# Attention scores on 32-row tiles of TensorE, with the maxima subtracted by VectorE, in a transformer layer on eight cores

## The chip, the cores and the metric

The kernel runs on all 8 cores of one Trainium2 chip. Each core takes 4 of the 32 sequences of 256 tokens and writes its own part of the result; the cores don't talk to each other. The metric is the device time in microseconds of the slowest core.

## The reference

A layer norm without weights feeds two branches whose results are added to the input: attention with 16 heads of dimension 8 and rotary positions, and a mixture of experts. All inputs are float32.

```python
xn = _layernorm(x, axis=-1)
q = _apply_rope((xn @ Wq.T + bq).reshape(B, L, 16, 8), cos, sin)
k = _apply_rope((xn @ Wk.T + bk).reshape(B, L, 16, 8), cos, sin)
v = (xn @ Wv.T + bv).reshape(B, L, 16, 8)
scores = einsum('bqhd,bkhd->bhqk', q, k) / sqrt(8)
attn = softmax(scores, axis=-1)
out = einsum('bhqk,bkhd->bqhd', attn, v).reshape(B, L, D) @ Wo.T + bo
...
# 32 experts of inner width 64, top 4 of the best 2 of 4 groups, and a shared one
hidden_vals = silu(einsum('th,eih->tei', tokens, gate_w)) * einsum('th,eih->tei', tokens, up_w)
mixed = (sel * topk_w[:, :, None]).sum(1)
x = x + attention(xn) + mixed + shared
```

## The kernel before

**Precision.** Products that need float32 accuracy are made of three matmuls on operands split into two rounded parts (`product`, L448 to 452; the split is one pass of ScalarE and one subtraction of VectorE or GpSimd). For queries and keys the three products are stacked in the contraction instead: a head of dimension 8 becomes 24 rows (`PARTS` = 3).

**Experts.** The 1024 tokens of a core are two halves of 512. For each half there are 17 expert steps (the shared expert and 16 pairs), 34 in all, numbered m. In each, TensorE makes `gate` and `up` (three matmuls of 512 columns each, into banks GB and UB), ScalarE the tanh (L726), VectorE two products (`gated`, L1014, and `times_up`, L1020), GpSimd the product with the routing weights (`weighted`, L829), ScalarE and GpSimd the split (`round_h`, L734; `rest_h`, L833), and TensorE `down`, three steps later, adding up in bank YB. The routing weights of each pair come from memory, spread over partitions (`spread`, on SyncE's queue, two slots).

**Attention.** A unit is 4 heads of one sequence; there are 16 units. Queries and keys are turned by the rotary tables, written to memory and read back with the heads' rows in place (`spill_out`, `load_q`, `load_k`). The keys of a unit's four heads lie stacked in 96 rows. For the queries each head has a copy of its own, in which the 72 rows of the other heads are zero; GpSimd clears half of that tile at the start, and one DMA of 1.5 MB inside SBUF (L400) copies the zeros to the other half. So a matmul over 96 rows gives one head's scores.

For each unit:
- `maxima`, in four quarters h (one head each): two matmuls of 256 columns with the queries on the partitions of the result (L519), and one maximum along the free axis on VectorE (L984) into MX.
- `turn_max`: TensorE transposes the unit's 8 columns of maxima into bank MB (L554); ScalarE negates them (L686), and a DMA writes them as row 96 of the query tile (L703). The keys have ones in row 96.
- `scores`, in four quarters of one key block and two heads: one matmul of 97 rows and 512 columns (L532), with the keys on the partitions of the result. So the exponent has its maximum subtracted in the matmul.
- `exponentials` on ScalarE (L712), 512 columns each.
- `values`: four matmuls on 32-column tiles for a pair of quarters (L548), once in two quarters; each appears as two instructions.
After two units their result is kept (L719), transposed (`turn_out`), divided by its last column (L990, L993), transposed back and projected (L565, L570), and added to the rows (L1009).

**Order.** All engines walk through one list of steps s, written out by hand. A step is a quarter unit of attention and a half expert step: `half(s)` gives q, and an even q is the `gate` of expert q/2, an odd one its `up`. `FIRST_HALVES` puts the first four half steps beside the start, and from `PAUSE` = 6 they run on. Scores follow maxima `BACK` = 8 steps later, values `PVLAG` = 2 after that. `turns_at(s)` lists what passes through bank MB (routing weights "w", "max", "out", "back", "wo", "y"); `misc_done` and `misc_used` count these in order. The routing of the second half of the tokens, ten parts of small operations on VectorE (`route(1, part)`), goes in every second step from 6 on. `WARM_STEPS` adds small matmuls that keep TensorE at work. SyncE's queue issues its DMAs in the order of its own walk through the steps.

## Time and profile before

| | us |
|---|---|
| median of 3 runs | 212.19 |
| lowest and highest run | 209.57 to 213.38 |
| profiled execution, span of the slowest core (core 1) | 209.8 |
| profiled execution, spans of the eight cores | 204.0 to 209.8 |

The span goes from a core's first to its last instruction; for the profiled execution no other time is on the page, and the span of its slowest core is 2.4 below the median of the runs. The profile is of core 1. Its mean granted TensorE clock is 0.922 of full speed. A row of a timeline has the start, the duration, the engine, the line, the operation, what is written and read, the shape and how many were merged; a matmul's duration reaches from its start until its result has landed, so the distance of two starts, not the duration, is what one costs in a stream.

### The profile page before, as it was taken

The numbers are of one execution on the slowest core, as the hardware profiler recorded it, in microseconds if no ns is written. First come the engines' busy times: TensorE is split into PE (matmuls) and PEld (weight loads), VectorE is DVE, ScalarE is ACT, GpSimd is POOL, SyncE is SP. The second block draws the span as 40 slices with busy tenths as digits, with TensorE's granted clock in tenths as the row PEclk, the third lists the DMA queues.
The fourth block names the chain that finished last, engine by engine and source line by source line (L and its number), as shares of the span: only waits on it lengthen the run. The fifth ranks groups of instructions, "written<-read, shape, count | busy, mean of one in ns | idle before, by whom it ended". The sixth has DMA issues, their size and how long they took to land.

```text
span 209.8 us, 3991 instructions; the slowest of 8 cores (204.0 to 209.8 us)
## 1 busy us (share of the span) xinstructions
PE 169.4 (81%) x974; PEld 124.2 (59%) x974; DVE 144.4 (69%) x326; ACT 101.4 (48%) x202; POOL 116.1 (55%) x95
## 2 busy tenths in 40 slices
PE   0069991804969699978859999999999999999993
PEld 0067980703958366745637776676677667766642
DVE  3567999602497988899995566766676766772542
ACT  0056660310024636733734766566657467457561
POOL 8233493542066667853967694465566556647600
PEclk9999997665596969999988999999999999999997
DMA  3882822413793329379150304313241431421001
GB/s 99 214 320 82 245 64 99 159 64 88 170 179 86 96 100 248 125 233 195 48 138 4 101 13 105 94 32 93 64 100 54 102 76 29 103 75 27 5 0 50
DMA packets 14166, 21.90 MB, mean 104 GB/s; under 512 B 1568, under 2 KB 6944, under 8 KB 14048
## 3 DMA queue, kind: packets, MB, share of 16 engines
q1 hardware_dynamic: 13072, 20.96, 36.7%
q10 hardware_dynamic: 1072, 0.69, 1.3%
q8 instruction: 9, 0.15, 0.3%
q14 instruction: 13, 0.11, 0.2%
HBM read 16.19 MB, written 3.80 MB: 95 GB/s over the span
## 4 chain that ended last, share of the span: by engine, by line
PE 61%; DVE 12%; DMA 11%; issue 8%; SPq 4%; ACT 1%; POOL 1%; DVEq 0%; ACTq 0%; POOLq 0%
PE bank L450 11%; PE bank L451 10%; PE bank L452 10%; PE bank L519 10%; PE bank L548 7%; DMA spill<-qk 6%; PE bank L532 6%; SPq L340 4%; DMA x_all<-x 3%; DVE MX L984 3%; DMA QM<-spill 2%; PE bank L560 1%; DVE chain L1014 1%; PE bank L446 1%; PE bank L570 1%
## 5 line engine op out<-in xcount | busy, mean ns | idle before, releaser
L829 POOL TENSOR_TENSOR chain<-chain,WB 128x512 f32<-128x512 f32 x31 | 40.0, 1290 | 47.6 <-DVE chain L1020 38.1
L984 DVE TENSOR_REDUCE MX<-bank 128x2 f32<-128x512 f32 x64 | 43.8, 687 | 24.0 <-PE bank L519 23.6
L712 ACT ACTIVATE PT<-bank 128x512 f32<-128x512 f32 x64 | 38.1, 595 | 26.1 <-PE bank L532 26.1
L519 PE MATMUL bank<-KS,QM 96*128 96x256 f32 x128 | 30.8, 327 | 19.1 <-DVE MX L984 10.1
L519 PEld LDWEIGHTS bank<-KS,QM 96*128 96x128 f32 x128 | 24.0, 211 | 34.2 <-issue 31.0
L833 POOL TENSOR_TENSOR h<-chain,h 128x512 fp32r<-128x512 f32 x32 | 41.3, 1290 | 2.3 <-ACT h L734 2.3
L1014 DVE SCALAR_TENSOR_TENSOR chain<-chain,bank 128x512 f32<-128x512 f32 x34 | 23.2, 683 | 21.0 <-ACT chain L726 21.0
L726 ACT ACTIVATE chain<-bank 128x512 f32<-128x512 f32 x34 | 20.3, 598 | 27.6 <-PE bank L452 27.3
L450 PE MATMUL bank<-xs,wm 128*128 128x512 f32 x68 | 28.6, 421 | 4.9 <-DVE chain L1014 4.9
L451 PE MATMUL bank<-xs,wm 128*128 128x512 f32 x68 | 27.9, 410 | 0.0
L452 PE MATMUL bank<-xs,wm 128*128 128x512 f32 x68 | 27.8, 410 | 0.0
L532 PE MATMUL bank<-QM,KS 97*128 97x512 f32 x64 | 26.0, 406 | 0.0
L1020 DVE SCALAR_TENSOR_TENSOR chain<-chain,bank 128x512 f32<-128x512 f32 x34 | 23.2, 683 | 3.1 <-PE bank L452 2.4
L446 PE MATMUL bank<-tab 128*128 128x128 f32 x76 | 13.5, 352 | 10.8 <-DMA tab<-table 10.8
L734 ACT ACTIVATE h<-chain 128x512 fp32r<-128x512 f32 x34 | 21.2, 623 | 0.0
L548 PE MATMUL bank<-PT,V 128*32 128x256 f32 x256 | 20.4, 391 | 0.0
L446 PEld LDWEIGHTS bank<-tab 128*128 128x128 f32 x76 | 13.3, 265 | 11.1 <-issue 10.7
L450 PEld LDWEIGHTS bank<-xs,wm 128*128 128x128 f32 x68 | 13.5, 198 | 6.7 <-issue 6.6
L808 POOL TENSOR_TENSOR wm<-stage,wm 128x384 fp32r<-128x384 f32 x12 | 12.1, 1012 | 8.4 <-ACT wm L657 8.2
L450 PE MATMUL bank<-h,wm 128*128 128x512 f32 x34 | 15.8, 466 | 0.2 <-DVE h L1035 0.2
L452 PEld LDWEIGHTS bank<-xs,wm 128*128 128x128 f32 x68 | 13.5, 198 | 3.2
L532 PEld LDWEIGHTS bank<-QM,KS 97*128 97x128 f32 x64 | 12.4, 194 | 3.3 <-issue 0.4
(111 smaller groups left out, 247.3 us busy)
## 6 DMA issues: line engine op xcount, KB each, us to landing
WB<-wide SPq DMA_DIRECT2D x32, 256.0 KB, 4.3
spill<-qk SPq DMA_DIRECT2D x12, 256.0 KB
stage<-moe_w SPq DMA_DIRECT2D x2, 1152.0 KB, 11.8
QM<-QM SPq DMA_DIRECT2D x1, 1536.0 KB, 10.8
KS<-spill SPq DMA_DIRECT2D x4, 384.0 KB, 9.3
QM<-spill SPq DMA_DIRECT2D x16, 96.0 KB
WB<-moe_w SPq DMA_DIRECT2D x1, 960.0 KB, 13.2
y<-x_all SPq DMA_DIRECT2D x4, 128.0 KB, 1.9
```

The lines of the kernel that those rows point to most:

```text
L446: pe.matmul(MB[:, 0:P], ident, ident, start=True, stop=True)
L450: pe.matmul(out, w1, x1, start=start, stop=False)
L451: pe.matmul(out, w2, x1, start=False, stop=False)
L452: return pe.matmul(out, w1, x2, start=False, stop=stop)
L519: last = pe.matmul(bank_of_max(s)[:, q * L:(q + 1) * L], QM[0:STACK, u % QM_SLOTS, h, q * P:(q + 1) * P], KS[b][0:STACK, g, :], start=True ...
L532: pe.matmul(SB[k % 2][:, :], KS[b][0:LMROW + 1, g, kb * P:(kb + 1) * P], QM[0:LMROW + 1, u % QM_SLOTS, 2 * hp:2 * hp + 2, :].rearrange("p ...
L548: last = pe.matmul(PVB[32 * j:32 * j + 32, (g % 2) * L:(g % 2 + 1) * L], V[:, b * QB + kb, GH * g + j, :], PT[:, k % 4, e * L:(e + 1) * L] ...
L712: act.activation(PT[:, k % 4, :], SB[k % 2][:, :], ACT.Exp, scale=1.0 / float(np.sqrt(np.float32(HD)))).then_inc(p_done, 1)
L829: pool.tensor_tensor(chain[:, m % CHAIN, :], chain[:, m % CHAIN, :], WB[:, w % WIDE_SLOTS, r % 2, :], ALU.mult).then_inc(c_done, 1)
L833: pool.tensor_tensor(h2[:, m % 2, :], chain[:, m % CHAIN, :], raw(h1[:, m % 2, :]), ALU.subtract).then_inc(h2_done, 1)
L984: v.tensor_reduce(MX[:, u % 2, h, :], bank_of_max(s)[:, :].rearrange("p (q c) -> p q c", q=QB), AX.X, ALU.max).then_inc(mx_used, 1)
L1014: v.scalar_tensor_tensor(ch, ch, 1.0, GB[:, :], ALU.add, ALU.mult).then_inc(a_done, 1)
```

## The change

- **Tiles.** The query tile QS and the key tile KS hold each head's 24 rows at partitions 0, 32, 64 or 96 of their own, for all four sequences, with no rows of zeros to pick a head. A matmul reads 24 or 25 partitions of one such quadrant. QS is cleared and KS set to one by GpSimd at the start; the DMA copy of zeros and those of the row of ones are gone. Row 24 of each quadrant is the row of ones and maxima.
- **Half units.** A step is now a pair of heads and a whole expert step: `attention(s)` makes the maxima of half unit s and the scores of half unit s - 3, alternating matmul by matmul. Since 3 is odd the two always use different pairs of quadrants. Each of the four matmuls of a block writes a bank of its own.
- **Maxima.** One maximum over both heads' banks (128 x 1024) writes into MX at columns 32h + 24, zeros elsewhere; two full transposes turn MX, and VectorE subtracts the result from QS (`shift_queries`), which leaves all rows but 24 as they are. ScalarE's negation and its DMA are gone.
- **Banks.** MB, for all turns, is now the first of the two banks of the maxima. So each turn waits for the maximum of its step, and `attention` waits until every earlier turn was read. The order of small things in a step changes with it: `gate`, `down`, first turn, `up`, further turns, `values`.
- **Exponentials** take both banks of scores at once (1024 columns). `values` takes a whole unit at a time.
- **Loads.** The keys come in four DMAs a sequence; the queries of all sequences have their own place and no longer wait for scores.
- **Start.** The first two expert steps are at steps -2 and -1, the next from step 3 on; steps 0 to 2 hold maxima alone, with 6 warming matmuls each (into YB).

```diff
-BACK = 8
-PVLAG = 2
-FIRST_HALVES = {-3: 0, -2: 1, -1: 2, 2: 3}
-PAUSE = 6
+LAG = 3
+VLAG = 4
+FIRST_HALVES = {-2: 0, -1: 1}
+PAUSE = 3
-WARM_STEPS = {4: 6, 8: 6}
+WARM_STEPS = {0: 6, 1: 6, 2: 6}
-ROUTE_STEP = 6
+ROUTE_STEP = 3
...
+        if s % 2 == 1 and 0 <= s // 2 < AU:
+            uses.append(("max", s // 2))
+        c, r = divmod(s - 2 * VLAG, 4)
+        if r == 0 and 0 <= c < AU // 2:
             uses.append(("out", c))
...
+        GB, UB, MXB, SB, PVB, YB, MB = bank[0], bank[1], bank[2:4], bank[4:6], bank[6], bank[7], bank[2]
...
-            sp.dma_start(raw(QM[0:STACK, GROUPS:QM_SLOTS]), raw(QM[0:STACK, 0:GROUPS])).then_inc(qm_copied, 16)
             spill_out(0, 0)
             spill_out(0, 1)
             load_k(0)
-            load_q(0, range(GH))
+            load_q(0)
...
+            def attention(s):
+
+                n = s - LAG
+                if 0 <= s < HALVES:
...
+                    wait(pe, mx_used, s)
+                    wait(pe, misc_used, max([misc[use] + 1 for use in misc if step_of[use] < s], default=0))
+                if 0 <= n < HALVES:
...
+                    pe.wait_ge(misc_used, misc["max", nu] + 1)
+                    wait(pe, p_done, n)
+                for block in range(2):
+                    if 0 <= s < HALVES:
+                        for e in range(2):
+                            r = QUAD * (2 * pair + e)
+                            last = pe.matmul(MXB[e][:, block * L:(block + 1) * L], QS[r:r + ROWS, u, block * P:(block + 1) * P],
+                                             KS[r:r + ROWS, b, g, :], start=True, stop=True)
+                        if block:
+                            last.then_inc(mx_done, 1)
+                    if 0 <= n < HALVES:
+                        for e in range(2):
+                            r = QUAD * (2 * npair + e)
+                            last = pe.matmul(SB[e][:, block * L:(block + 1) * L], KS[r:r + ROWS + 1, nb, ng, block * P:(block + 1) * P],
+                                             QS[r:r + ROWS + 1, nu, :], start=True, stop=True)
+                        if block:
+                            last.then_inc(s_done, 1)
...
             def turn_max(u):
-                pe.wait_ge(mx_used, 4 * (u + 1))
-                return pe.transpose(MB[0:GH * QB, 0:P], MX[:, u % 2].rearrange("p h q -> p (h q)"), ident)
+                pe.wait_ge(mx_used, 2 * (u + 1))
+                for q in range(QB):
+                    last = pe.transpose(MB[:, q * P:(q + 1) * P], MX[:, q, :], ident)
+                return last
...
+                act.activation(PT[:, 2 * pair:2 * pair + 2, :], psum[:, 4:6, :], ACT.Exp,
...
+            pool.memset(raw(QS[:, :, :]).rearrange("p u c -> p (u c)"), 0.0).then_inc(qs_clear, 1)
+            pool.memset(raw(KS[:, :, :, :]).rearrange("p b g c -> p (b g c)"), 1.0).then_inc(ks_ones, 1)
...
+                v.tensor_reduce(columns[:, 2 * pair:2 * pair + 2, :, ROWS], psum[:, 2:4, :].rearrange("p e (q c) -> p e q c", q=QB),
+                                AX.X, ALU.max).then_inc(mx_used, 1)
+
+            def shift_queries(u):
+                v.wait_ge(misc_done, misc["max", u] + 1)
+                v.tensor_tensor(QS[:, u, :], raw(QS[:, u, :]), MB[:, 0:L], ALU.subtract).then_inc(misc_used, 1)
```

TensorE's queue in the stretch that it sets, before, from the `up` of one expert step through the next `gate` and `down`: L450 to L452 are a product of experts (`wm` its weights, `xs` the tokens, `h` the hidden values), L519 maxima, L532 scores, L548 values.

```order
L450 MATMUL bank<-xs,wm 128x512
L451 MATMUL bank<-xs,wm 128x512
L452 MATMUL bank<-xs,wm 128x512
L532 MATMUL bank<-QM,KS 128x512
L548 MATMUL bank<-PT,V 32x256 x4
L519 MATMUL bank<-KS,QM 128x256 x2
L450 MATMUL bank<-xs,wm 128x512
L451 MATMUL bank<-xs,wm 128x512
L452 MATMUL bank<-xs,wm 128x512
L532 MATMUL bank<-QM,KS 128x512
```

The same place after: L427 to L429 are the experts' product, L532 values, L510 maxima, L517 scores.

```order
L427 MATMUL psum<-xs,wm 128x512
L428 MATMUL psum<-xs,wm 128x512
L429 MATMUL psum<-xs,wm 128x512
L532 MATMUL psum<-PT,V 32x256 x8
L510 MATMUL psum<-KS,QS 128x256 x2
L517 MATMUL psum<-QS,KS 128x256 x2
L510 MATMUL psum<-KS,QS 128x256 x2
L517 MATMUL psum<-QS,KS 128x256 x2
L427 MATMUL psum<-xs,wm 128x512
L428 MATMUL psum<-xs,wm 128x512
L429 MATMUL psum<-xs,wm 128x512
```

The scores left their place between `gate` and `down` and stand among the maxima, between `up` and `gate`, in matmuls of half the columns; the value matmuls of a whole unit stand in one group of eight.

VectorE's queue in the same stretch, before: L984 is a maximum, L1014 `gated`, L1020 `times_up`.

```order
L984 TENSOR_REDUCE MX<-bank 128x2 [waits mx_done,misc_done]
L1014 SCALAR_TENSOR_TENSOR chain<-chain,bank 128x512 [waits t_done]
L984 TENSOR_REDUCE MX<-bank 128x2 [waits mx_done]
L1020 SCALAR_TENSOR_TENSOR chain<-chain,bank 128x512 [waits u_done,a_done]
L984 TENSOR_REDUCE MX<-bank 128x2 [waits mx_done]
L1014 SCALAR_TENSOR_TENSOR chain<-chain,bank 128x512 [waits t_done]
```

The same place after, an odd step and the even one behind it: L951 is the maximum, L956 the subtraction from the queries, L986 `gated`, L992 `times_up`.

```order
L951 TENSOR_REDUCE MX<-psum 128x2x2 [waits mx_done]
L956 TENSOR_TENSOR QS<-QS,psum 128x256 [waits misc_done]
L986 SCALAR_TENSOR_TENSOR chain<-chain,psum 128x512 [waits t_done]
L992 SCALAR_TENSOR_TENSOR chain<-chain,psum 128x512 [waits u_done,a_done]
L951 TENSOR_REDUCE MX<-psum 128x2x2 [waits mx_done]
L986 SCALAR_TENSOR_TENSOR chain<-chain,psum 128x512 [waits t_done]
```

The two maxima of a step became one, and in every odd step the subtraction stands between it and `gated`, behind TensorE's transposes (`misc_done`).

## Rows read from the trace of the kernel before

**Rows 1.** Page, part 2: busy tenths in 40 slices of 5.2 us.

```profile
PE   0069991804969699978859999999999999999993
DVE  3567999602497988899995566766676766772542
```

**Rows 2.** Stretches of core 1: length, busy us by engine (instructions), clock, DMA.

```profile
49.40:65.10 15.70, 13.09 (x60) 11.32 (x61) 11.17 (x32) 2.85 (x7) 5.19 (x5) 0.72 0.62 135
65.10:107.30 42.20, 35.51 (x199) 24.59 (x198) 38.67 (x82) 23.22 (x50) 29.05 (x25) 0.93 0.52 145
107.30:197.60 90.30, 88.77 (x542) 63.01 (x543) 59.17 (x100) 54.10 (x110) 56.84 (x47) 0.98 0.27 68
197.60:209.80 12.20, 8.05 (x54) 4.43 (x52) 5.03 (x9) 4.97 (x9) 0.74 (x1) 0.91 0.07 21
```

**Rows 3.** Waits of VectorE between 57 and 110: total us, times, longest.

```profile
DVE MX L984 <- PE bank L519: 4.3, 9, 1.9
```

**Rows 4.** Timeline of TensorE around one group of values.

```profile
190.98 0.39 PE L452 MATMUL bank<-xs,wm 128*128 128x512 f32 x1
191.21 0.39 PE L532 MATMUL bank<-QM,KS 97*128 97x512 f32 x1
191.53 0.64 PE L548 MATMUL bank<-PT,V 128*32 128x256 f32 x8
192.10 0.50 PE L450 MATMUL bank<-xs,wm 128*128 128x512 f32 x1
192.44 0.40 PE L451 MATMUL bank<-xs,wm 128*128 128x512 f32 x1
```

**Rows 5.** Timeline of TensorE, a pair of maxima and what follows.

```profile
112.21 0.40 PE L519 MATMUL bank<-KS,QM 96*128 96x256 f32 x2
112.44 0.40 PE L450 MATMUL bank<-xs,wm 128*128 128x512 f32 x1
```

**Rows 6.** Timeline of TensorE, two of 24 matmuls of 160 columns in a stream.

```profile
22.73 0.28 PE L450 MATMUL bank<-wa,xs 128*128 128x160 f32 x1
22.84 0.28 PE L451 MATMUL bank<-wa,xs 128*128 128x160 f32 x1
```

**Rows 7.** Groups of instructions by form: count, busy us, mean ns, idle before.

```profile
L984 DVE TENSOR_REDUCE MX<-bank 128x2 f32<-128x512 f32 x64 | 43.8, 687 | 24.0 <-PE bank L519 23.6
L519 PE MATMUL bank<-KS,QM 96*128 96x256 f32 x128 | 30.8, 327 | 19.1 <-DVE MX L984 10.1 <-DMA QM<-spill 9.0
L548 PE MATMUL bank<-PT,V 128*32 128x256 f32 x256 | 20.4, 391 | 0.0
L1009 DVE TENSOR_TENSOR x_all<-bank,x_all 128x256 f32<-128x256 f32 x4 | 1.7, 420 | 0.2 <-PE bank L570 0.2
```

**Rows 8.** Timeline of VectorE from the first routing part on.

```profile
58.98 1.30 DVE L946 TENSOR_SCALAR sc<-sc 128x64 f32<-128x64 f32 x2
...
61.35 0.67 DVE L1014 SCALAR_TENSOR_TENSOR chain<-chain,bank 128x512 f32<-128x512 f32 x1
61.95 0.68 DVE L984 TENSOR_REDUCE MX<-bank 128x2 f32<-128x512 f32 x1
62.55 0.67 DVE L1020 SCALAR_TENSOR_TENSOR chain<-chain,bank 128x512 f32<-128x512 f32 x1
...
64.03 1.18 DVE L915 MAX8 top<-sfc 128x8 f32<-128x8 f32 x16
```

**Rows 9.** Chain that ended last: start, us, what.

```profile
32.69 13.47 DMA spill<-qk
...
47.97 3.51 DMA QM<-spill
```

**Rows 10.** Stretches as in rows 2, for the DMA share at the end.

```profile
20.00:26.00 6.00, 6.00 (x40) 5.34 (x39) 5.25 (x9) 3.35 (x7) 3.25 (x3) 1.00 0.93 255
28.00:40.00 12.00, 7.05 (x42) 6.51 (x41) 11.57 (x47) 2.63 (x5) 5.63 (x5) 0.73 0.26 91
```

**Rows 11.** Timeline of TensorE, a group of 6 warming matmuls.

```profile
53.88 2.76 PE L446 MATMUL bank<-tab 128*128 128x128 f32 x12
```

**Rows 12.** Timeline at the end: the last `up` and the last stores.

```profile
197.62 0.40 PE L450 MATMUL bank<-xs,wm 128*128 128x512 f32 x1
206.93 1.08 SPq L387 DMA_DIRECT2D y<-x_all  x2
```

More of the change, by code:

```diff
@@ L279, in program @@
         mx_used = sem("mx_used")
-        m_in = [sem(f"m_in{n}") for n in range(2)]
         s_done = sem("s_done")
@@ L621, in _ @@
             for s in STEPS:
[L622 removed]
+                m = expert(s)
                 if s in WARM_STEPS:
[L625 removed]
                     warm(WARM_STEPS[s])
[L627 to L645 removed]
+                attention(s)
+                if 0 <= m < MU:
+                    gate(m)
+                if s < 0:
+                    warm(WARM_ROUTING[s - STEPS.start])
+                if 0 <= m - DOWN_LAG < MU:
+                    down(m - DOWN_LAG)
+                uses = turns_at(s)
+                for use in uses[:1]:
+                    turn(use, TURNS[use[0]], s)
+                if 0 <= m < MU:
+                    up(m)
+                for use in uses[1:]:
+                    turn(use, TURNS[use[0]], s)
+                u, r = divmod(s - VLAG, 2)
+                if r == 0 and 0 <= u < AU:
+                    values(u)
         @block.scalar
```

320 lines of the change are left out of this document (128 added, 192 removed).

## The prediction

> **What bounds the kernel now.** I read the slices of the page first, then the table of stretches, then the timelines of TensorE and VectorE inside them. The slices show two regimes after the prologue: VectorE near its limit in the middle, TensorE full from there to the end [rows 1]. I cut the span where three instructions start: the `gated` of expert step 3 (65.1), the `gated` of expert step 11 (107.3), the `up` of the last expert, 33 (197.6) [rows 2].
> - 49.4 to 65.1: the first maxima wait for queries that come back through memory; the clock is mostly low.
> - 65.1 to 107.3: VectorE is busy 38.7 of 42.2 us. It routes the second half of the tokens besides its steady work: 5.27 us for each of 8 expert steps.
> - 107.3 to 197.6: TensorE is busy 88.8 of 90.3 us, VectorE only 59.2 and ScalarE 54.1. So these 22 steps, 4.10 us each, are worth exactly what the change takes off TensorE.
> - 197.6 to the end: a tail of hand-overs.
> Only the third stretch pays for TensorE time, at most 22 of the steps.
>
> **TensorE's step, before.** At full clock a 512-column matmul starts every 0.23 us [rows 4]; two of 256 columns take 0.23 together, 0.12 each [rows 5]. One step (an expert and half a unit) holds nine expert matmuls (2.09), four of maxima (0.47), two of scores (0.46), one group of values, and transposes. The value group sits on 32-column tiles. The scores ahead of it start at 191.21, so they are through at 191.44; the next matmul but one starts at 192.44, so the next began in effect at 192.21: 0.77 in all [rows 4]. Eight value matmuls lie within 0.64 while one alone lasts 0.39 [rows 7], so there are two rounds of 0.24 with four tiles side by side, and 0.29 of the 0.77 is the switch of tiling: 0.09 going in (191.44 to 191.53), 0.20 coming out. 2.09 + 0.93 + 0.77 = 3.79; transposes make up the rest of the 4.10.
>
> **After, the attention part.** Maxima and scores keep their columns: eight matmuls of 256 in each step, 0.94 in a row. They now stand on four different 32-row tiles and write four banks. I take them as two rounds of 0.12, 0.24 in all, since that is how the column tiles behave [rows 4]. What no row shows is whether a 128-column weight load into one row tile can run beside a load into another. From below: 0.24. From above: loads one after another. A stream of full loads with only 160 columns behind each runs at 0.11 per matmul, and 160 columns alone would be 0.07, so 0.11 is what a load takes when it cannot hide [rows 6]; eight are 0.88, the same as now. I take 0.24, because the value loads are the only tile loads in the trace and do not queue, and keep 0.88 as the other end.
> The Trainium skill (TensorEngine Tiling (Array Packing), Key Properties) says that different tiles load and multiply in parallel, and that a change of tiling mode drains the engine; for column tiles the trace agrees with both (0.24 a round, 0.29 a switch pair), for row tiles no run here shows it yet. The Trainium skill (TensorE: Matmul & The Clock Gate, Measured speedup vs the span model) has 3.07 times for four row tiles; as an estimate that makes 0.31 of the 0.94, 0.07 a step more than my value. The same page (The mechanism) says a load hides behind a running matmul only when their row groups differ; here full-row matmuls follow each other at 0.23 with a load each [rows 4], so the trace disagrees and there are no exposed loads to win back.
>
> **After, the rest of TensorE's step.** Each attention part is now fenced by switches. Per two steps there are five: one into values (0.09), four into 128-column work (0.20 each), 0.89; before, two value groups cost 0.58. The maxima's transpose becomes two of full size, +0.11 per two steps. Values keep their rounds. So per two steps 8.20 - 1.38 + 0.31 + 0.11 = 7.24, or 3.62 per step.
>
> **The waits that come with it.** The transposes share a bank with the maxima, so the next maxima wait for the reader of every turn. In an odd step the chain is: switch 0.2, maxima 0.24, landing 0.3 (a 256-column matmul lasts 0.33 [rows 7]), one maximum over 1024 elements, transposes 0.22 and landing 0.2, subtraction, hand-overs 0.15. The maximum over 512 is 687 ns with a spacing of 0.6 [rows 7, 8]; for 1024 I bound it by 1.1 and 1.37 and take 1.2. The subtraction of 128x256 is like the addition of L1009, 420 ns [rows 7]. Sum 2.9. TensorE has work for 2.96 beside it (switches, maxima, gate, down, transposes, up): a tie, so I charge 0.1 a step (0 to 0.35). What is queued behind the waiting subtraction on VectorE are `gated` and `times_up`; TensorE needs them one expert matmul group later, and VectorE has 2.9 us of work in 3.7. Two steps hold two turns (15 and 23): 1.5 together. The negation on ScalarE and its DMA of one row go; that path was not on the end.
>
> **The sum**, against the profiled execution's span of 209.8:
> - Third stretch: 22 x 3.72 + 1.5 = 83.3 against 90.3: -7.0. Ends: 22 x 3.55 = 78.1 (-12), and with 0.64 more a step (loads in a row) +7.1.
> - Routing stretch: VectorE sets it. One maximum over 1024 costs what two over 512 do. Four odd steps add a subtraction (0.45) and the wait for the transposes (0.65) in the middle of VectorE's queue: +4.4. VectorE loses 4.3 us waiting for maxima there now [rows 3]; I let half go: +2.0. Ends 0 and +4.4.
> - Start: the 1.5 MB copy of zeroed queries ran on all engines from 20 to 26 (0.93 share, 255 GB/s), the spill behind it on four of sixteen (0.26, 91 GB/s) [rows 10]; its last piece landed at 46.2, and the last queries at 51.5 [rows 9]. Without the copy I take 3.0 off (ends 1.5 and 4.5): maxima start at 48.6. The four loads of the keys in place of one lie before the wait for the spilled queries. Then the first steps are a chain with a new wait in each: maxima 0 to the first maximum 2.1; twelve warming matmuls in between (2.76 at low clock [rows 11]); maxima 1, maximum, transposes, subtraction at 6.8; the third warming group, maxima 2, maximum to about 10.2; step 3 with its transposes and subtraction to 12.6; the first routing part 2.4 (58.98 to 61.35 before), `gated` and `times_up` to 16.3, the maximum and the MAX8 row (1.2) to 18.5 [rows 8]. So `gated` 3 starts at 48.6 + 18.5 = 67.1 against 65.13: +2.0 (ends -1 and +5). The memset of the keys, which I count like that of the queries in before, lies on GpSimd at a time when that engine has nothing to work on yet.
> - Tail: from the last `up` 12.2 before [rows 12]. The last values now stand right behind that `up`, where four scores and two value groups followed; the chain down, keep, transpose, add, store I make 10.5: -1.7 (ends -3 and 0).
> Sum +2.0 + 2.0 - 7.0 - 1.7 = -4.7, a span of 205.1. The runs have a median of 212.19, 2.4 above the profiled span, and I keep that distance: 207.5 us. A measurement of this kernel tells about 2% (4.2 us) from no change, so the forecast lies just beyond it.
>
> **Rivals.**
> 1. Weight loads of row tiles go one after another (or the tiles are not concurrent at all). Place: each attention part of the third stretch; price 0.64 x 22 = 14.1; total 207.5 + 14.1 = 221.6, slower. It decides as soon as the part takes more than 0.24 + 4.7/22 = 0.45 us. For: the loads at 0.11 each [rows 6]. Against: the value tiles [rows 4]. Chance 0.17.
> 2. The hand-over chain replaces TensorE as the bound: a maximum of 1.37 and slower hand-overs cost 0.35 in odd steps and as much where other turns stand in even ones, 0.33 a step instead of 0.1. Total +5: 212.5, no change. For: the tie above. Against: VectorE's slack in the third stretch [rows 2]. Chance 0.2.
> 3. The start and the routing stretch cost nothing, as the finer waits of before disappear: 4 less, 203.5. Chance 0.05.
> Forecast as summed: 0.58.
>
> **How the numbers follow.** The forecast's own range is 202 to 212, from the bounds of start, routing and tail. The range of 8 in 10 is 201 to 219: it takes in rivals 2 and 3 and stops short of rival 1's centre. Faster by over 2%: 0.7 of the forecast and rival 3, 0.45. Within 2%: 0.3 of it and most of rival 2, 0.32. Slower: rival 1, a little of the others, 0.23.
>
> **What would show it.** In the profile after: eight attention matmuls in two rounds about 0.12 us apart (0.11 apart each would be rival 1); steps of 3.7 us in the last two thirds, with TensorE still over 93% busy there (below 90% is rival 2); a maximum of about 1.2 us; first maxima near 48.6; routing steps near 5.5. If the third stretch is short and the total is not, the start took the gain back. I am wrong in the main point if the third stretch shrinks by less than 3 us.

## The result: 4.0% slower, where a gain of 2% was forecast

The changed kernel takes 219.72 us (median of 4 runs, 218.58 to 220.1); the kernel before took 212.37 beside it (209.57 to 213.38). The ratio is 1.0398, 95% interval 1.031 to 1.0486. The profiled execution's spans are 212.2 to 217.0 us, the slowest core is 6. Some executions of a program on all cores come out longer whatever the kernel, with a lower clock on one die; the ratios leave them out, and the one profile of such an execution, that of e14_copy9, serves as a hint at most.

The four stretches of the prediction, in one profiled execution of each kernel. Each mark is the start of an instruction on VectorE (the first maximum and three of `gated`); its median over the eight cores is taken, and a stretch is the distance of two such medians. Taken on each core first, the median of a stretch can come out up to 0.9 us otherwise (before 89.2 and after 91.1 for the third), so differences below 1 us say little:

| | first maximum at | to `gated` 3 | to `gated` 11 | to `gated` 33 | to the end | end |
|---|---|---|---|---|---|---|
| before | 48.4 | 13.7 | 42.2 | 89.5 | 12.1 | 205.8 |
| after | 50.4 | 18.5 | 41.6 | 91.3 | 13.4 | 215.2 |
| difference | +2.0 | +4.8 | -0.6 | +1.8 | +1.3 | +9.4 |

Core 1, on which the rows of before were read, was late at the start there: its `gated` 3 stood at 65.1 [rows 2], the median of the cores is 62.1. In the profile after no core's is below 67.0. So what the forecast called +2.0 at the start is +6.8. In all, 14 us were missed between the marks, 8.8 of them in the third stretch.

Slices of the page of after, to be laid beside [rows 1]:

```profile
PE   0079794536568977969499979989969999999853
DVE  3464999712368598797977376776666876754622
```

The nines of TensorE in the second half are broken by eights, a seven and a six. The stretches of core 6 (first maxima, `gated` 3, `gated` 11, the last `up`, end), beside [rows 2]:

```profile
50.80:69.10 18.30, 13.42 (x69) 10.25 (x70) 10.58 (x29) 4.06 (x6) 5.43 (x5) 0.69 0.42 102
69.10:110.60 41.50, 33.33 (x220) 19.81 (x218) 33.59 (x78) 21.22 (x33) 26.46 (x24) 0.91 0.56 151
110.60:202.20 91.60, 83.48 (x600) 51.55 (x600) 60.59 (x89) 53.11 (x80) 57.60 (x48) 0.99 0.27 64
202.20:217.00 14.80, 8.47 (x47) 5.46 (x45) 5.27 (x10) 3.02 (x6) 1.99 (x2) 0.72 0.07 19
```

In the third stretch TensorE has 5.3 us less to do than before and idles 8.1 us, where it idled 1.5. No other engine is above 67%. So no engine is at its limit, and the time lies in hand-overs between engines. TensorE's timeline of one step and a half there, core 6 (an even step with a turn "back", then an odd one with a turn of maxima):

```profile
150.90 0.38 PE L510 MATMUL psum<-KS,QS 24*128 24x256 f32 x2 [0.19 <-issue]
150.90 0.39 PE L517 MATMUL psum<-QS,KS 25*128 25x256 f32 x2
151.09 0.30 PE L510 MATMUL psum<-KS,QS 24*128 24x256 f32 x2
151.12 0.28 PE L517 MATMUL psum<-QS,KS 25*128 25x256 f32 x2
151.34 0.50 PE L427 MATMUL psum<-xs,wm 128*128 128x512 f32 x1
...
152.61 0.40 PE L429 MATMUL psum<-h,wm 128*128 128x512 f32 x1
153.31 0.41 PE L551 MATMUL psum<-tab,ON 128*128 128x128 f32 x2 [0.31 <-DVE MX L951]
153.48 0.48 PE L427 MATMUL psum<-xs,wm 128*128 128x512 f32 x1
...
157.06 0.40 PE L429 MATMUL psum<-h,wm 128*128 128x512 f32 x1
157.55 0.41 PE L539 MATMUL psum<-tab,MX 128*128 128x128 f32 x2
```

The eight attention matmuls run as two rounds (150.90 and 151.09 to 151.12), four tiles side by side, loads included. From the first start to the last it is 0.24 over the stretch (5.26 us in 22 steps), and 0.22 more to the next `gate`. The second round mostly starts 0.22 behind the first, not the 0.12 of the forecast; but 0.46 to the `gate` is near what it had in sum, 0.24 for the rounds and 0.20 for the switch. Elsewhere time is lost: the turn starts 0.70 behind the last matmul of `down` at 152.61, where 0.23 is what such a matmul takes, since it waits for the maximum (L951); the attention part starts late too. The same view, grouped over the whole stretch (distances from the last matmul of one part to the first of the next, core 6):

| from, to | count | mean us | free |
|---|---|---|---|
| `down`, turn of maxima | 9 | 0.49 | 0.23 |
| `down`, turn "out" | 5 | 0.62 | 0.23 |
| `down`, turn "back" | 3 | 0.69 | 0.23 |
| `down`, projection "wo" | 3 | 0.55 | 0.23 |
| `down`, turn "w" | 1 | 0.63 | 0.23 |
| `up`, attention in even steps | 9 | 0.52 | 0.32 |
| turn y, attention | 1 | 1.74 | 0.32 |
| turn of maxima behind "w", attention | 1 | 1.31 | 0.32 |

("Free" is the distance where nothing is waited for: 0.32 is `up` to values, with a switch of tiling.) The excess is 7.0 us ahead of turns and 4.2 ahead of attention, 11.2 together. I had charged 3.7. The means of the other cores are within 0.03 us of these, but for one 1.16 in place of 1.31.

VectorE's timeline of core 1 shows where a turn's wait comes from:

```profile
150.79 0.42 DVE L956 TENSOR_TENSOR QS<-QS,psum 128x256 fp32r<-128x256 f32 x1 [0.87 <-PE psum L539]
151.13 0.68 DVE L986 SCALAR_TENSOR_TENSOR chain<-chain,psum 128x512 f32<-128x512 f32 x1
151.91 0.69 DVE L992 SCALAR_TENSOR_TENSOR chain<-chain,psum 128x512 f32<-128x512 f32 x1
152.52 1.22 DVE L951 TENSOR_REDUCE MX<-psum 128x4 f32<-128x1024 f32 x1
```

The subtraction waited 0.87 for the transposes and held up `gated` and `times_up`; the next maximum starts behind those at 152.52, 0.4 after its matmuls landed, and the next turn waits for it in an even step, where I had counted no chain. This is read from the timeline of one core; no run takes it apart.

### The profile page after: what moved, and what is told of

Same layout as the page of the kernel before. It is cut to its first block, busy times and chain, and to the rows that moved or that the text cites. A ratio compares the mean times of both kernels' runs of the same rounds, so it can differ in the third digit from the quotient of the medians.

```text
span 217.0 us, 3952 instructions; the slowest of 8 cores (212.2 to 217.0 us)
## 1 busy us (share of the span) xinstructions
PE 164.6 (76%) x1066; PEld 109.0 (50%) x1066; DVE 141.1 (65%) x310; ACT 97.7 (45%) x154; POOL 119.2 (55%) x96
## 4 chain that ended last, share of the span: by engine, by line
PE 39%; DMA 17%; DVE 16%; issue 11%; SPq 9%; POOL 3%; ACT 2%; DVEq 0%; ACTq 0%; POOLq 0%
PE psum L427 8%; DVE MX L951 7%; DMA woT<-wo_w 7%; PE psum L532 6%; DMA spill<-qk 6%; PE psum L429 6%; PE psum L428 6%; DVE chain L986 4%; PE psum L510 4%; SPq L343 3%; PE psum L539 3%; DMA WB<-wide 3%; PE psum L423 2%; PE psum L546 2%; DVE chain L992 1%
## 5 line engine op out<-in xcount | busy, mean ns | idle before, releaser
L686 ACT ACTIVATE PT<-psum 128x1024 f32<-128x1024 f32 x32 | 32.8, 1024 | 50.0 <-PE psum L517 50.0
L951 DVE TENSOR_REDUCE MX<-psum 128x4 f32<-128x1024 f32 x32 | 39.1, 1223 | 22.8 <-PE psum L510 22.8
L427 PE MATMUL psum<-xs,wm 128*128 128x512 f32 x68 | 34.0, 500 | 9.4 <-DVE chain L986 6.8
L992 DVE SCALAR_TENSOR_TENSOR chain<-chain,psum 128x512 f32<-128x512 f32 x34 | 23.4, 687 | 7.9 <-PE psum L429 5.1
L428 PE MATMUL psum<-xs,wm 128*128 128x512 f32 x68 | 28.5, 418 | 0.0
L429 PE MATMUL psum<-xs,wm 128*128 128x512 f32 x68 | 28.4, 418 | 0.0
L986 DVE SCALAR_TENSOR_TENSOR chain<-chain,psum 128x512 f32<-128x512 f32 x34 | 23.1, 681 | 6.3 <-ACT chain L700 5.4
L510 PE MATMUL psum<-KS,QS 24*128 24x256 f32 x128 | 17.1, 344 | 11.3 <-DMA QS<-spill 5.3
L423 PE MATMUL psum<-tab 128*128 128x128 f32 x88 | 15.7, 352 | 11.4 <-DMA tab<-table 11.4
L510 PEld LDWEIGHTS psum<-KS,QS 24*128 24x128 f32 x128 | 10.7, 198 | 24.1 <-issue 24.0
L423 PEld LDWEIGHTS psum<-tab 128*128 128x128 f32 x88 | 15.4, 267 | 12.1 <-issue 11.6
L700 ACT ACTIVATE chain<-psum 128x512 f32<-128x512 f32 x34 | 20.2, 594 | 2.6 <-PE psum L429 2.5
L427 PEld LDWEIGHTS psum<-xs,wm 128*128 128x128 f32 x68 | 13.4, 197 | 15.7 <-issue 11.9
L532 PE MATMUL psum<-PT,V 128*32 128x256 f32 x256 | 18.9, 417 | 0.0
L776 POOL TENSOR_TENSOR wm<-stage,wm 128x384 fp32r<-128x384 f32 x12 | 12.1, 1008 | 11.8 <-ACT wm L640 11.4
L427 PE MATMUL psum<-h,wm 128*128 128x512 f32 x34 | 14.6, 429 | 4.8 <-POOL h L801 2.7
L956 DVE TENSOR_TENSOR QS<-QS,psum 128x256 fp32r<-128x256 f32 x16 | 6.7, 421 | 15.9 <-PE psum L539 15.9
L517 PE MATMUL psum<-QS,KS 25*128 25x256 f32 x128 | 16.6, 337 | 0.0
L429 PEld LDWEIGHTS psum<-xs,wm 128*128 128x128 f32 x68 | 13.8, 202 | 3.3
```

The costliest lines, as they stand in the source:

```text
L423: pe.matmul(YB[:, 0:P], ident, ident, start=True, stop=True)
L427: pe.matmul(out, w1, x1, start=start, stop=False)
L428: pe.matmul(out, w2, x1, start=False, stop=False)
L429: return pe.matmul(out, w1, x2, start=False, stop=stop)
L510: last = pe.matmul(MXB[e][:, block * L:(block + 1) * L], QS[r:r + ROWS, u, block * P:(block + 1) * P], KS[r:r + ROWS, b, g, :], start=True ...
L532: last = pe.matmul(PVB[32 * j:32 * j + 32, (g % 2) * L:(g % 2 + 1) * L], V[:, b * QB + kb, GH * g + j, :], PT[:, j, kb * L:(kb + 1) * L], ...
```

## The experiments

The last four columns are taken as in the table above ("3rd stretch" is `gated` 11 to 33). Ratios are to the kernel before on the same chip, with the 95% interval. Of the single edits that saved time only e6 has an interval clear of the changed kernel's, and that by a hair (1.0308 against 1.0310); what one edit does is read from the stretches and gaps. e8 is the sum of the edits of e1, e2, e3, e6 and e7.

| | ratio | first max. | to `gated` 3 | 3rd stretch | tail |
|---|---|---|---|---|---|
| after | 1.040 (1.031 to 1.049) | 50.4 | 18.5 | 91.3 | 13.4 |
| e1_waits | 1.026 (1.019 to 1.034) | 50.6 | 17.3 | 89.4 | 13.7 |
| e2_split | 1.029 (1.022 to 1.035) | 49.8 | 18.6 | 87.8 | 13.8 |
| e3_nowarm | 1.031 (1.026 to 1.035) | 50.2 | 15.6 | 92.0 | 13.9 |
| e4_grouped | 1.044 (1.038 to 1.051) | 50.5 | 17.8 | 92.5 | 13.2 |
| e5_pairs | 1.052 (1.045 to 1.060) | 49.6 | 18.5 | 93.6 | 14.4 |
| e6_yw | 1.025 (1.019 to 1.031) | 50.2 | 18.6 | 90.2 | 13.0 |
| e7_tail | 1.028 (1.020 to 1.035) | 49.5 | 18.6 | 92.1 | 11.7 |
| e8_combo | 0.967 (0.961 to 0.973) | 50.4 | 15.4 | 83.1 | 11.6 |
| e9_first | 0.966 (0.963 to 0.970) | 48.2 | 15.4 | 84.2 | 11.6 |
| e10_copy | 1.053 (1.049 to 1.057) | 51.1 | 17.3 | 91.9 | 13.8 |
| e11_pause2 | 0.991 (0.987 to 0.994) | 50.5 | 13.7 | 84.7 | 13.6 |
| e12_pause1 | 0.987 (0.982 to 0.993) | 49.0 | 9.3 | 85.8 | 15.4 |
| e13_partner | 0.959 (0.952 to 0.967) | 48.7 | 15.4 | 83.4 | 11.6 |
| e14_copy9 | 0.967 (0.959 to 0.975) | not used | | | |
| e15_pairs9 | 0.976 (0.970 to 0.981) | 48.7 | 15.7 | 84.5 | 11.6 |

**e1_waits.** The waits that block are put last, and `turn_max`'s own, which `turn` has already done, goes.

```diff
 turn:
-                wait(pe, mx_used, min(s + 1, HALVES))
                 wait(pe, misc_used, misc[use])
+                wait(pe, mx_used, min(s + 1, HALVES))
 turn_max:
-                pe.wait_ge(mx_used, 2 * (u + 1))
 attention:
-                    wait(pe, misc_used, max([misc[use] + 1 ...
-                    pe.wait_ge(misc_used, misc["max", nu] + 1)
                     wait(pe, p_done, n)
+                    wait(pe, misc_used, max([misc[use] + 1 ...
```

(In the last three steps, which have scores alone, the wait for the turn of maxima stays, behind that for `p_done`.)

> Only waits of TensorE are dropped or reordered, none that a result needs: in turn() the wait for misc_used goes ahead of the one for the maximum, the second wait for the maximum in turn_max goes, and attention() waits for misc_used once and last. Theory H (hand-overs through the shared bank stand in series with TensorE's work, and each further wait behind the one that blocks costs 0.11 us, as the wait instructions in the changed kernel's trace stand 0.106 us apart): 0.2 us less ahead of each of 16 transposes of maxima, 0.2 ahead of each even attention part, 0.1 at other turns, so 4 to 7 us less than the changed kernel, ratio to before 1.04 -> 1.01 to 1.02. Rival V (VectorE's own queue sets the step, TensorE only follows): no change, ratio 1.04.

The turn of maxima came 0.28 behind `down` and not 0.49, attention 0.35 behind `up` and not 0.52 (medians over the cores); the stretch lost 1.9 us. That is less than the gaps gave: the excess ahead of turns and attention fell by 4.4 us, but the distance from the attention part to the next `gate` grew from 0.22 to 0.28, 1.3 us in 22 steps. Why it grew no run shows. In the changed kernel's records each wait queued behind the one that blocks starts 0.106 us after the last (core 1: 151.251, 151.357, 151.463, then the first load at 151.539). The Trainium skill (Perfetto Trace Analysis, Identifying Dependency Chains) says that further conditions may become instructions ahead of the one that waits; the trace agrees and prices one at 0.106 us.

**e2_split.** One maximum per head, 512 elements each; the turns other than that of the maxima need only the first, since only bank 2 is shared.

```diff
-                v.tensor_reduce(columns[:, 2 * pair:2 * pair + 2, ...psum[:, 2:4, :]...).then_inc(mx_used, 1)
+                for e in range(2):
+                    v.tensor_reduce(columns[:, 2 * pair + e, ...psum[:, 2 + e, :]...).then_inc(mx_used, 1)
 turn:
+                wait(pe, mx_used, min(2 * s + (2 if use[0] == "max" else 1), 2 * HALVES))
```

(The counts in the other waits for a maximum double.)

> The maximum over two banks (128x1024, 1.22 us) becomes two over one bank each (128x512); turns other than those of maxima wait for the first alone. Theory H: the 17 other turns lose their wait for the maximum of about 0.4 us, the turns of maxima wait as long as before plus up to 0.15 (two of 0.6 spacing against 1.22): 4 to 6 us less than the changed kernel, ratio 1.01 to 1.02. Rival V: VectorE's time is the same, so no change, ratio 1.04, or slightly more.

`down` to "out" fell from 0.62 to 0.26, "back" from 0.69 to 0.23, "wo" from 0.55 to 0.23; the turn of maxima rose to 0.56. The turn "w" fell from 0.63 to 0.24. By these gaps that is 3.9 us less, and the stretch is 3.5 shorter. This is the largest saving of a single edit in the third stretch: the merged maximum had made these twelve turns wait for a bank that they don't use.

**e3_nowarm.** `WARM_STEPS = {}`.

> The 6 warming matmuls of each of steps 0, 1 and 2 are left out (they compute nothing). In the changed kernel each group (2.9 us at the low clock, 1.5 at the full one) stands ahead of the next maxima. Theory S (the first steps are a chain, and the warming groups lie on it): gated 3 starts 3 us earlier (68.9 -> 66, median of cores), the end 2 to 3 us earlier, ratio 1.03. Rival C (they buy the clock): the clock stays low longer, products of 512 columns start 0.43 apart instead of 0.23, and the time is the same or up to 4 us worse.

The chain to `gated` 3 is 2.9 shorter: the warming matmuls stood in front of the maxima that the chain waits for [rows 11]. The clock is then low for longer (core 6: the expert matmuls at 59.98 and 60.40 are 0.42 apart, 1.2 GHz; in the changed kernel those at 61.55 and 61.78 are 0.23 apart). The profiled end still comes 2.3 us earlier (212.9 against 215.2).

**e4_grouped.** All four maxima are written ahead of all four scores.

> In attention() the four matmuls of maxima stand ahead of the four of scores instead of alternating with them, so two tiles run at a time instead of four. Theory H with TensorE's work in series with the waits: each attention part takes 0.48 instead of 0.24 us on TensorE, the maxima as early as before, so 0.24 x 32 = 7 us more at most, 5 likely, ratio 1.06. Rival V: the maxima come as early as before, TensorE has slack, no change, ratio 1.04.

The distance from the first attention start to the last stayed at 0.24 us, so no two rounds came on top. Timeline of TensorE, core 2 of this kernel (L518 are now the scores):

```profile
150.23 0.39 PE L510 MATMUL psum<-KS,QS 24*128 24x256 f32 x2 [0.19 <-issue]
150.25 0.38 PE L518 MATMUL psum<-QS,KS 25*128 25x256 f32 x2
150.43 0.31 PE L510 MATMUL psum<-KS,QS 24*128 24x256 f32 x2
150.47 0.28 PE L518 MATMUL psum<-QS,KS 25*128 25x256 f32 x2
```

In the program both blocks of maxima stand first; on the engine the first scores start at 150.25, ahead of the maxima's second block at 150.43. A matmul of a free tile went ahead of one whose tile was busy. The alternation by hand changes nothing that can be measured here.

**e5_pairs.** Maxima and scores on the same two tiles: `npair = 1 - n % 2`, in `attention` and in the exponentials.

> The scores of a step take the same pair of row tiles as its maxima, so only two tiles are in use at a time and the eight matmuls of 256 columns need four rounds instead of two; the banks, the waits and the rest of the order stay as they are. Theory (TensorE's work and the hand-overs stand in series): the attention part grows from 0.24 to 0.47 us, and the program by 0.23 x 22 to 0.23 x 32 = 5 to 7.5 us, a ratio to the kernel before of about 1.07. Rival (the hand-over chain on VectorE is the bound and TensorE has slack): the part grows and the time does not, ratio 1.04. If the four-tile concurrency that I read from the trace were an artefact of the records, neither would change.

The attention part (first start to last) grew from 0.24 to 0.43 us, 4.5 in the stretch, but the stretch only by 2.3 (2.9 taken on each core first). The turns gave 3.2 back: the turn of maxima stood 0.38 behind `down`, not 0.49, "out" 0.45 and not 0.62, "back" 0.47 and not 0.69. Between my two ends: part in series, part in the shade of the chain. The four rounds of an attention part, core 5 of this kernel:

```profile
151.18 0.39 PE L510 MATMUL psum<-KS,QS 24*128 24x256 f32 x2
151.41 0.28 PE L517 MATMUL psum<-QS,KS 25*128 25x256 f32 x2
151.53 0.28 PE L510 MATMUL psum<-KS,QS 24*128 24x256 f32 x2
151.65 0.28 PE L517 MATMUL psum<-QS,KS 25*128 25x256 f32 x2
```

The second round again stands 0.23 behind the first, and each further one 0.12. So a round does cost 0.12, and four tiles do run at once; the rest of the 0.44 to the next `gate` lies half behind the first round and half behind the last.

**e6_yw.** `Y_AT = 22, 38`, `W_STEPS = (-1, 14)`.

> The turn of the first half's result (y) goes from step 23 to 22 and the second load of routing weights (w) from 15 to 14, that is into even steps, where value matmuls stand behind the turn. Theory: the two longest waits of the third stretch (attention behind y 1.74 us, behind w and max 1.31 us, against 0.5 in other odd steps) go down to about that, 2.0 us less in all, ratio about 1.03. Rival (the turns wait for a late reader wherever they stand, since what is in front of them on ScalarE or VectorE is late): no change, 1.04.

The two long gaps are gone (y to values 0.20), some others grew (attention 0.54, "out" 0.67, "w" 0.90), and the stretch is 1.1 us shorter (0.4 taken on each core first). The ratio fell by 1.5%, 3 us, and the profiled end by 1.8; the intervals touch at 1.031, so only the order of size is sure.

**e7_tail.** `rest_h(m - 2)` of the last two expert steps ahead of the turns' readers on VectorE. In the kernel of after, core 6, it stood behind them:

```profile
206.40 0.40 PE L429 MATMUL psum<-h,wm 128*128 128x512 f32 x1
206.64 0.60 PE L546 MATMUL psum<-tab,OT 128*128 128x128 f32 x4
207.34 0.26 DVE L962 RECIPROCAL rs<-psum 128x16 f32<-128x16 f32 x1 [1.63 <-PE psum L546]
207.71 0.29 DVE L965 TENSOR_TENSOR ON<-psum,rs 128x128 f32<-128x128 f32 x1
207.91 0.68 DVE L1007 TENSOR_TENSOR h<-chain,h 128x512 fp32r<-128x512 f32 x1
208.74 0.69 PE L427 MATMUL psum<-h,wm 128*128 128x512 f32 x1 [1.51 <-DVE h L1007]
209.23 0.63 PE L428 MATMUL psum<-h,wm 128*128 128x512 f32 x1
```

> VectorE makes the remainder of h of the last two expert steps ahead of the readers of that step's turns, not behind them. Theory: in the tail the last down no longer waits for the division of the last output unit (it waited 1.51 us for h): the tail of 13.4 us from gated 33 to the end shortens by 1.3 to 1.9 and the rest stays, ratio about 1.032. Rival (the last projection is later than the last down anyway, and sets the end): at most 0.4 us.

The tail lost 1.7 us. The same places in e7, core 0:

```profile
202.23 0.69 DVE L1007 TENSOR_TENSOR h<-chain,h 128x512 fp32r<-128x512 f32 x1 [0.88 <-ACT h L708]
202.84 0.25 DVE L962 RECIPROCAL rs<-psum 128x16 f32<-128x16 f32 x1
...
203.07 0.48 PE L427 MATMUL psum<-h,wm 128*128 128x512 f32 x1 [0.80 <-DVE h L1007]
...
203.38 0.40 PE L428 MATMUL psum<-h,wm 128*128 128x512 f32 x1
```

VectorE waited for the division's input with `rest_h` queued behind; with the order turned, the last `down` also comes before the clock falls: from 203.38 the next of its matmuls is 0.24 away (203.62), and the granted clock was 1.00 until 208; in the changed kernel the next behind 209.23 is 0.43 away (209.66), at a granted clock of 0.71 from 208 to 210. So a part of the 1.7 is clock.

**e8_combo.** The five together.

> All of these at once: attention's waits placed at what needs them, a maximum of each head by itself, no warming matmuls, y and w in even steps, the remainder of h ahead of the turns' readers. Each alone saved (against the changed kernel): waits 2.7, split 2.2, no warming 1.7 us, and the last two are expected to save 2.0 and 1.6. Theory (they are separate gaps in series): 8 to 10 us less than the changed kernel, ratio 0.99 to 1.00. Rival (they share one chain, so that the second saving finds the slack already used): 4 to 6 less, ratio 1.01 to 1.02.

15.4 us less than the changed kernel by the ratios (0.0726 of 212), 14.7 by the profiled ends, and 3.3% faster than the kernel before. Both the theory (8 to 10) and the rival (4 to 6) had too little. One by one the five give 12.9 by the ratios, which is no clear difference: the changed kernel's own interval counts five times in it. The gaps show it better. Of the excess in the third stretch, by medians over the cores and with the turns behind `up` counted too, the single edits e1, e2 and e6 took 5.9 us ahead of turns and 4.0 ahead of attention, and e8 took 5.6 and 3.9 (and lost 1.5 behind the attention part, as e1 lost 1.3). So these savings add up. The third stretch of e8, core 0:

```profile
107.40:191.40 84.00, 82.31 (x605) 52.47 (x604) 60.60 (x108) 53.30 (x80) 56.87 (x46) 0.98 0.25 68
```

The median over the cores is 83.1 us, TensorE 98% busy in this row. So a gain of the size that I had forecast for this stretch (83.3) is in the new program. That it comes from the tiles fits the kernel before, where TensorE idled only 1.5 of 90.3 us and better hand-overs had little to win; the changed kernel spent it on hand-overs.

**e9_first.** e8 with two semaphores for a sequence's queries.

```diff
-                        pe.wait_ge(q_in[b], 16 * GH)
+                        pe.wait_ge(q_in[b][0], 16 * GH // 2)
+                    if s % (2 * GROUPS) == 1:
+                        pe.wait_ge(q_in[b][1], 16 * GH // 2)
```

> e8_combo with one more edit: the queries of a sequence have two semaphores, one for the first two heads' DMAs and one for the others, so the first half unit waits for two of the four query loads (they are issued 0.76 us apart). Theory: the first maximum comes 1.5 us earlier and everything behind it with it, 1.5 us less than e8_combo, a ratio to the kernel before of 0.96. Rival (the second half unit then waits for the other two heads as long as before): less than 0.4 us, 0.967.

The first maximum came 2.2 us earlier and the profiled end 1.5 us, the ratio did not move. The repeat, e13_partner, gave 0.959 on the chip on which e8 had 0.967: the intervals overlap, and whether 1.5 us reach the time is not settled.

**e10_copy.** The changed kernel with the copy back.

```diff
+            sp.wait_ge(qs_clear, 1)
+            sp.dma_start(raw(spare[:, :, :]), raw(QS[0:96, :, :])).then_inc(qs_copied, 16)
             spill_out(0, 0)
             spill_out(0, 1)
             load_k(0)
+            sp.wait_ge(qs_copied, 16)
             load_q(0)
```

> The changed kernel with a DMA copy of 1.5 MB inside SBUF put back where the kernel before had it: from the cleared query tile to a spare tile, ahead of the spills on SyncE's queue, and the query loads wait for it. My prediction took 3.0 us for its removal; by that the first maximum moves from 50.4 to 53.4 and the ratio from 1.04 to about 1.054. Theory now (the last spill lasts 13.5 us from issue to landing with the copy, in the kernel before, and without it, in the changed one, so the copy was hidden by work that is late anyway): first maximum within 0.5 us of 50.4 and ratio 1.04.

The profile has the first maximum 0.7 later, just outside the theory (within 0.5), the time is 2.3 us longer, near what my prediction gives (ratio 1.053 for 1.054). The 0.7 says little: in the profiles without the copy and with the same start the first maximum stands anywhere from 49.5 to 50.6, in e10 at 51.1. SyncE's queue in e10, core 0, and its last spill in the chain of waits:

```profile
6.17 0.64 SPq L381 DMA_DIRECT2D spare<-QS  x1
26.07 8.80 SPq L329 DMA_DIRECT2D spill<-qk  x6
```

```profile
32.19 13.48 DMA spill<-qk
```

This run does not put the copy back where it was. There it is issued at 5.9 to 8.2 us (eight cores) and lands 19.7 later (core 0). In the kernel before it stood behind the copies of the row of ones and was issued at 16.1 to 19.2. The queue there, core 0 and then core 1:

```profile
16.12 0.54 SPq L400 DMA_DIRECT2D QM<-QM  x1
22.57 7.02 SPq L340 DMA_DIRECT2D spill<-qk  x6
42.46 3.23 SPq L355 DMA_DIRECT2D QM<-spill  x4
```

```profile
19.09 0.52 SPq L400 DMA_DIRECT2D QM<-QM  x1
24.74 8.73 SPq L340 DMA_DIRECT2D spill<-qk  x6
46.29 3.23 SPq L355 DMA_DIRECT2D QM<-spill  x4
49.38 1.57 PE L519 MATMUL bank<-KS,QM 96*128 96x256 f32 x4 [8.30 <-DMA QM<-spill]
```

The eight cores of before fall in two groups. On four (0, 3, 4, 6) the copy is issued at 16.1 to 16.5, the first query load 19.6 to 19.9 behind the first spill, and the first maximum comes at 46.5 to 47.2. On the other four it is issued at 18.4 to 19.2, the load 21.5 to 22.7 behind, and the maximum at 49.5 to 50.9. Without the copy (after) the load is 19.5 to 19.8 behind on every core. So by the trace of before the copy cost nothing on four cores and at most 1.9 to 3.1 us on the four where it ran late, core 1 (1.9) among them. That the copy is the cause is argued from one trace: no run puts a copy at 19 us.

The chain of waits of the changed kernel, core 6:

```profile
31.61 13.54 DMA spill<-qk
45.27 0.76 SPq L335
46.07 0.76 SPq L335
46.87 0.76 SPq L335
47.67 2.80 DMA QS<-spill
50.82 0.80 PE psum L510 x4
```

The last spill takes 13.5 us with the copy ([rows 9], e10) and without. What the changed kernel added is below it: four query loads are issued (0.76 each) before the first maxima may start, where before each head had a semaphore of its own and the first load (46.29 on core 1) was enough for the first maxima (49.38). By medians the first load is issued at 43.9 against 44.5 before, and the first maxima start on TensorE at 49.5 against 47.5.

**e11_pause2, e12_pause1.** e8 with `PAUSE = 2`, e9 with `PAUSE = 1`.

> e8_combo with the experts one step earlier: the third expert step stands beside attention step 2 and not 3, so two steps with attention alone remain at the start, not three, and the last step of scores has no expert beside it. Theory (each step at the start costs its chain of 3.9 us whatever stands beside it, while the step won at the end is a hand-over chain of about 1.5 to 2): 1.5 to 2.5 us less than e8_combo, ratio about 0.958. Rival (the routing of the second half and the split of expert weights on ScalarE and GpSimd are late for it, so experts wait): no change or slower, 0.967 to 0.975.

> e9_first with the experts two steps earlier, beside attention step 1 on. Theory as in e11_pause2: twice its saving at the start and a little less back at the end, ratio about 0.945 to 0.95. Rival: the routing weights of expert step 2 come too late (they are spread over the partitions at about 52 us), and the end is now set by attention's own last steps: no better than e11_pause2 with the earlier start, 0.955 to 0.96.

The start got shorter by 1.7 and 6.1 us, where the theory had 3.9 for each step, and the second stretch longer: 44.9 and 46.2 us against 40.1 and 39.7. Both ratios, 0.991 and 0.987, are worse than their theories and their rivals had. The waits of e11, core 1, from 50 to 108:

```profile
POOL wm L777 <- ACT wm L641: 16.2, 5, 12.0
ACT wm L641 <- DMA stage<-moe_w: 11.4, 1, 11.4
```

ScalarE waited once, 11.4 us, for the last chunk of expert weights from memory, and the experts stood behind it. Over the cores this wait is 6.6 to 11.4 us in e11, 6.2 to 9.8 in e12, and at most 2.1 in e8 and 1.5 in e9. The rival that I gave for e11 (experts wait for their weights) is what happened, though the DMA was late and not the split. So the start is as early as the weights allow in this order of SyncE's queue, where their DMA is issued at 83.3 (e11, core 1; e8 85.1). Issuing it earlier was not tried.

**e13_partner, e14_copy9, e15_pairs9.** On one chip: e9 again, e9 with the copy, e9 with two tiles at a time. At this point it was open what the copy is worth and how much of TensorE's work is in series.

> e9_first once more, as the partner on one chip of e14_copy9 and e15_pairs9: 0.966, with a first maximum near 48.2 us and the span between gated 11 and gated 33 near 84.

> e9_first with the 1.5 MB copy put back ahead of the spills. If the copy costs what e10_copy's time says (2.3 to 2.7 us), the ratio is 0.978 and the first maximum or the spills ahead of it must be 2.5 us later than in e13_partner. If it costs what e10_copy's profile says (0.7 us at the first maximum), the ratio is 0.969.

> e9_first with maxima and scores on the same pair of row tiles, as in e5_pairs. There 4.5 us more of TensorE's attention work made the third stretch 2.3 us longer, since the turns waited less. Theory: the hand-overs that swallowed the other half are eased here, so more of the 4.5 us shows, 3.5 to 4.5 in the third stretch, ratio 0.984 to 0.988. Rival (the chain behind the maxima still swallows half): 2.3, ratio 0.977.

The copy, issued as early as in e10 (5.5 to 8.4 us), costs 0.7% here, 1.5 us, with intervals that overlap. With e10 that makes 1.5 to 2.7 us by times. A hint of where it lies: in both kernels the distance from the first spill to the first query load is that of the kernels without a copy (19.6 us), and it is the first spill that comes later, at 24.9 in e10 and 26.1 in e14 against 24.2 in the changed kernel and 24.1 in e13. An early copy would then delay what stands ahead of the spills, where that of before (e10 above) delayed the spills themselves. Two tiles in place of four cost 1.6%, 3.4 us, of which 1.1 in the third stretch and 2.1 in the second (42.2 against 40.1). The total is what the rival expected (0.977), and the theory's 3.5 to 4.5 in the third stretch is refuted; taken on each core first its stretch grew by 1.7. The attention parts grew by 4.5 us there, as in e5. The turns gave back 1.2 (turn of maxima 0.34 to 0.23) and the distance behind the attention part 1.4 (attention to `gate` 0.28 to 0.22), which leaves 1.8. In e5 the turns alone gave back 3.2. That hand-overs and TensorE's work simply add up is refuted; they overlap in part.

## Why the prediction was wrong, step by step

- **Attention part, 0.24 us.** Held in sum: 0.46 from its first start to the next `gate` against 0.24 and 0.20 for the switch, with rounds of 0.12 (e5). That the second round stands 0.22 behind the first was not foreseen. The ground was thin: the value tiles of [rows 4] are side by side, but their rounds of 256 columns stand 0.24 apart and not 0.12. The Trainium skill (TensorEngine Tiling (Array Packing), Key Properties) says that different tiles load and multiply in parallel; for row tiles the trace now agrees. The 0.31 estimated from the 3.07 times of the Trainium skill (TensorE: Matmul & The Clock Gate, Measured speedup vs the span model) was too much: with 0.20 for the switch it makes 0.51 for the 0.46 measured. Rival 1 did not happen.
- **TensorE's step, 3.62 us.** Nearly held: on core 6 the stretch is 91.8 from `gated` 11 to `gated` 33; less 11.2 of waits that is 80.6, 3.66 a step.
- **"I charge 0.1 a step (0 to 0.35)", and 1.5 for two turns.** This is the step that failed: 11.2 us and not 3.7. The turns w and y took 2.8 of it, not 1.5, and the steps 8.4, 0.38 each, just above my upper end. It makes 7.5 of the 8.8 us by which the third stretch missed (+1.8 for -7.0, where I had called myself wrong in the main point at less than 3 us of shrinking); most of the rest is that core 1's stretch in before (90.3) was 0.8 longer than the median. I had the chain of an odd step as a tie with TensorE's work and stopped there. Three things were left out: the even steps, whose turns wait for the same merged maximum (e2: 3.5 us); each wait's own 0.106 us on TensorE's queue (e1: 1.9); and that a maximum which starts behind a delayed `times_up` passes the delay on (read from the timeline of core 1 above). The reading "VectorE has 2.9 us of work in 3.7", as the ground against rival 2, was a share, and a share says nothing of a chain. Rival 2 named the mechanism, even steps included, and had 0.33 a step, though its maximum of 1.37 was not there (1.22); TensorE is 91% busy in the third stretch, just above the 90 that I gave as its mark.
- **Start, +2.0.** Measured +6.8. Of the 4.8 missed, 1.8 is `gated` 3 at 68.9 and not 67.1: the first maxima start at 49.5 and not 48.6, and the chain behind them takes 19.4 and not 18.5. The forecast took 3.0 for the copy, and the trace of before has at most 1.9 for it on core 1. It took this off 51.5, called the landing of the last queries, which was that of the third head's, so the 0.8 of the fourth was not in it. Two things went the other way, by luck: core 1's first spill was 0.5 later than the median after, and a query load lands in 2.8 us and not 3.5. The other 3.0 of the 4.8 is the reference: I took the difference from core 1, a late one of before (65.1, median 62.1), as the same mark on the other cores shows.
- **Routing stretch, +2.0.** Measured -0.6. On core 6 VectorE is busy 33.6 us of 41.5 there. It waited 3.5 for the transposes (I had 2.6), and GpSimd 9.2 for routing weights from memory. What sets the stretch now no run took apart, so why the cost did not show stays open.
- **Tail, -1.7.** Measured +1.3. The values do stand right behind the last `up`, but VectorE's queue has `rest_h` behind a division that waits (e7: 1.7), and the forecast did not follow VectorE's order there. The other 1.3 of the 3.0 missed stays open.

## What to carry to other kernels

When a change gives two users one buffer, count the waits of every user, in every step, not only those of the longest chain: here the hand-overs around a merged maximum and a shared bank took back what four tiles side by side gave. Before a gain is written off, look at the hand-overs: with the same tiling and five small edits the kernel went from 1.040 to 0.967. And take a start from all the cores, not from the one on the page: those of before fall in two groups 3 us apart.

## What the runs showed of the hardware

- Matmuls of 24 or 25 rows and 256 columns on four row tiles start within 0.01 us of each other, loads included. A further round costs 0.12 us, but the second stands 0.22 behind the first (after; e5: 151.18, 151.41, 151.53, 151.65).
- TensorE starts a matmul of a free row tile ahead of an earlier one whose tile is busy (e4: 150.25 ahead of 150.43). The Trainium skill (TensorE: Matmul & The Clock Gate, The mechanism) says that matmuls start and end in program order; the trace of e4 disagrees for the starts.
- A fulfilled semaphore wait ahead of a matmul costs TensorE 0.106 us when it comes behind one that blocks (after, core 1, three waits from 151.251).
- SyncE's queue issues query loads of 24 rows 0.76 to 0.80 us apart (after, core 6, 45.27 to 47.67).
- The last spill through memory takes 13.5 us from issue to landing, with 1.5 MB copied inside SBUF ahead of it (before, cores 0 and 1; e10, core 0) and without (after, core 6); on core 7 of before, with the copy late, it took 15.3.
